# Last stage of a two-layer decoder: an early maximum over partitions, VectorE rounding, split first pieces, single last tiles

## Chip, core and metric

One core of one Trainium2 chip runs the whole program. The metric is the device time of one execution in microseconds (us). Engines are named as in the profile: PE is TensorE, DVE is VectorE, ACT is ScalarE, POOL is GpSimd, SP issues most transfers.

## What is computed

A decoder of two layers over x of shape (2, 1024, 256): attention, cross-attention and a feed-forward part in each layer, every one followed by a residual sum and a layer norm. The change touches the last feed-forward part, which quantises its activations, and one place in the first self-attention where GpSimd has nothing to do. The last part of the reference, with the weights `lpbq_dequant`ed to 4 bits in blocks of 32:

```python
def act_qdq(x):                       # 16 bits, one scale for the whole tensor
    scale = jnp.maximum(jnp.max(jnp.abs(x)) / 32767.0, 1e-12)
    return jnp.clip(jnp.round(x / scale), -32768.0, 32767.0) * scale
x = act_qdq(x)
up = act_qdq(x @ lpbq_dequant(w_up).T)
gate = act_qdq(x @ lpbq_dequant(w_gate).T)
sig = fixed_qdq_u16(jax.nn.sigmoid(gate))       # multiples of 1/65536
gate = act_qdq(gate * sig)
o = act_qdq(gate * up)
return o @ lpbq_dequant(w_down).T
...
x = _layernorm(x + _L1_ffn_ref(x, L1_ffn_w_gate, L1_ffn_w_up, L1_ffn_w_down), axis=-1)
```

Each of the five `act_qdq` needs the largest magnitude of a whole tensor before its first element can be rounded.

## The kernel before

The program is written engine by engine: one instruction list for each, in the order of the code, tied by named semaphores. An engine runs its list strictly in that order, so the place of a line in its engine's function is its place in the queue.

Tokens lie in 16 tiles of 128 (T = 16), four groups of 512 (G4 = 4). The 768 inner channels lie in six blocks of 128 (IC = 6). `X` holds tokens on partitions, `XT` the turned copy with the 256 features on partitions in two halves (KD = 2). `GF` and `UF` hold gate and up for all tokens, channels on partitions.

The last stage, in order:

1. VectorE normalises the last tiles and takes the largest magnitude of each (L1141), then of all (L1187). TensorE turns the four groups (L1475), ScalarE copies each to `XT` (L535).
2. A maximum over partitions: VectorE signals `amax`, GpSimd runs `partition_all_reduce` (L442, in `largest`), signals `gmax`, and VectorE makes the scale with three operations on one element a partition (`scale`, L1180 to L1182). This happens five times in the stage and nowhere else in the kernel.
3. VectorE rounds `XT` group by group: multiply and add MAGIC = 12582912 (L1195), subtract it (L1196), signal `xq`.
4. TensorE makes gate and then up (L1804): 48 outputs of 128 channels by 512 tokens, of two matmuls each (one for each half of `XT`), through four banks. ScalarE copies each out (L675), VectorE takes its maxima (L1185, L1206). Output 2 also waits until all four groups are in `XT`, output 0 for nine copied groups of weights (`wqT`).
5. Gate is scaled, put through the sigmoid and rounded; its magnitudes `gi` and those of up, `ui`, are multiplied for the largest product. For this ScalarE writes `ui` block by block over all 2048 tokens (L695, with one block of `gi`, L669, ahead of the fifth), and VectorE multiplies and takes the maximum (L1257), block by block behind it.
6. Down. Per tile: ScalarE scales gate and up to int16 (`f_signed`, L706 and L707, four buffers), VectorE multiplies them (`f_product`, L1264), then multiplies by the scale and adds MAGIC (`f_round`, L1278), ScalarE subtracts MAGIC (L716) and signals `f_oi`, TensorE multiplies with the down weights (L1812, six matmuls a tile). VectorE runs eight rounds ahead, then alternates: for each entry of `FINAL` it waits for the matmuls (`down_mm`), adds to the residual (L1288), takes statistics (L893, L896), runs up to four further rounds, waits for GpSimd's inverse root (L342, L344, `ln_rstd`) and normalises (L901). SP then stores the entry (L319). `FINAL` is three entries of four tiles and two of two.

In the first self-attention GpSimd adds the projection's bias to `X` (L362) and then has nothing to do until the layer norm behind it. The rounds of step 6 are:

```python
def f_round(t):
    o = UF[:, :, P * t:P * t + P]
    dve.wait_ge(sem("f_o"), t + 1)
    dve.tensor_scalar(o, o, sc[:, 34:35], MAGIC, ALU.mult, ALU.add).then_inc(sem("f_round"), 1)
    if t + 2 < T:
        f_product(t + 2)
```

Of the kernel before, what the change touches and what calls it, by code (L numbers as in the profile page):

```python
# [11 lines left out]
ACT = mybir.ActivationFunctionType  # L12
ALU = mybir.AluOpType
AX = mybir.AxisListType
MAXABS = bass.bass_isa.ReduceOp.absmax

P = 128
B, L, D = 2, 1024, 256
T = B * L // P
TB = T // B  # L20
KD = D // P
# [9 lines left out]
I1, IC = 768, 768 // P  # L31
# [7 lines left out]
MAGIC = 12582912.0  # L39
# [26 lines left out]
WQ_LAST = ((4, 5), (6, 7), (8,), ())  # L66
SI_DVE = (0, 2, 4)
G2_AT = 17
FINAL = ((0, 4), (4, 4), (8, 4), (12, 2), (14, 2))


def decoder(nc, a, out):
    w_kept = nc.dram_tensor("w_kept", (P, 18, D), F32, kind="Internal").ap()
    with ExitStack() as ctx:
        sems = {}

        def sem(name):
            if name not in sems:
                sems[name] = ctx.enter_context(nc.semaphore(name))
            return sems[name]  # L80
# [4 lines left out]
        PS = ctx.enter_context(nc.psum_tensor("banks", [P, 8, 512], F32))  # L85
# [19 lines left out]
        keep = Bump(0, 5000)  # L105
# [2 lines left out]
        ident16 = keep(P, dt=F16)  # L108
        ones = keep(1)
        qeps = keep(1)  # L110
        minus_magic = keep(1)
        gate_top = keep(IC * G4 + 4)
        gate_top16 = keep(2, dt=I16)
        expo = keep(16)
# [5 lines left out]
        xmax = keep(T)  # L120
        ec = keep(1)
        jred = keep(1)
        sc = keep(40)
# [20 lines left out]
        wdT = low3(IC, D)  # L144
# [51 lines left out]
        XT = at(24576)(KD, T * P)  # L196
# [38 lines left out]
        UF = f1(IC, T * P)  # L235
        GF = f1(IC, T * P)
        f2 = at(24576)
        ui = f2(IC, T * P, dt=I16)
        gi = f2(IC, T * P, dt=I16)
        si = [f2(T * P, dt=U16) for _ in range(2)]  # L240
        spent = Bump(5000, 5000 + 2 * KD * I1)(T * P)
# [10 lines left out]
        def bank(n, dt=F32):  # L252
            v = PS[:, n, :]
            return v if dt == F32 else v.bitcast(dt)

        block = ctx.enter_context(nc.Block())
        sgn = lambda c, o: -1.0 if (c, o) in NEGATIVE else 1.0

# [65 lines left out]
        def _(pool):  # L324
# [7 lines left out]
            pool.memset(ones, 1.0).then_inc(sem("const"), 1)  # L332
            pool.memset(qeps, QUAT_EPS / QK_UP ** 2).then_inc(sem("const"), 1)
            pool.memset(expo, -0.5).then_inc(sem("const"), 1)
            pool.memset(minus_magic, -MAGIC).then_inc(sem("magic"), 1)
            pool.memset(Gm.rearrange("p b l -> p (b l)"), 0.0).then_inc(sem("const"), 1)
            for w in range(2):
                pool.memset(VS[w].rearrange("p t h w -> p (t h w)"), 0.0).then_inc(sem("const"), 1)
# [9 lines left out]
            for t in range(T):  # L348
# [8 lines left out]
                    pool.wait_ge(sem("nrm"), t - 1)  # L357
                pool.tensor_tensor(n2[t % 2], s4[:, :, 0], s4[:, :, 1], ALU.add).then_inc(sem("n2"), 1)

            pool.wait_ge(sem("x_tr"), T)  # L360
            for g in range(G4):
                ins = pool.tensor_tensor(X[:, 4 * g:4 * g + 4, :], X[:, 4 * g:4 * g + 4, :],  # L362
                                         bq4[:, 3:4, :].to_broadcast([P, 4, D]), ALU.add)
# [90 lines left out]
        def _(act):  # L454
# [8 lines left out]
            for c in (1, 3):  # L463
                for o in range(NQ):
                    ins = act.activation(Wq4[64:128, c // 2, :, DQ * o:DQ * o + DQ], wraw[64:128, :, c ^ o, :], ACT.Copy, scale=sgn(c, o))
# [174 lines left out]
            for n in range(UX):  # L640
                g, m = n // 8, n % 8
# [29 lines left out]
            for n in range(2 * IC * G4):  # L671

                g, c = n // IC % G4, n % IC
# [4 lines left out]
                c = m // 2  # L678
# [13 lines left out]
            for c in range(IC):  # L692
                if c == 0:
                    act.wait_ge(sem("f_u_scale"), 1)
                act.activation(ui[:, c, :], UF[:, c, :], ACT.Abs, scale=sc[:, 26:27]).then_inc(sem("f_ui"), 1)  # L695
                if c == IC - 3:
                    g2_magnitude(IC - 1)

            def f_signed(t):

                if t >= 4:
                    act.wait_ge(sem("f_o"), t - 3)
                else:
                    act.wait_ge(sem("f_p"), IC)
                tile = slice(P * t, P * t + P)
                act.activation(g_signed[t % 4], GF[:, :, tile], ACT.Copy, scale=sc[:, 37:38])  # L706
                act.activation(u_signed[t % 4], UF[:, :, tile], ACT.Copy, scale=sc[:, 26:27]).then_inc(sem("f_signed"), 1)  # L707

            for t in range(4):
                f_signed(t)  # L710
            act.wait_ge(sem("magic"), 1)
            for t in range(T):

                act.wait_ge(sem("f_round"), t + 1)
                o = UF[:, :, P * t:P * t + P]
                act.activation(o, o, ACT.Identity, bias=minus_magic[:, 0:1]).then_inc(sem("f_oi"), 1)  # L716
                if t + 4 < T:
                    f_signed(t + 4)


        @block.vector
        def _(dve):
            chain = [0]

            def link(ins):

                chain[0] += 1
                ins.then_inc(sem("dve_chain"), 1)
                dve.wait_ge(sem("dve_chain"), chain[0])
# [10 lines left out]
            for c in (0, 2):  # L740
                for o in range(NQ):
                    ins = dve.tensor_scalar(Wq4[0:64, c // 2, :, DQ * o:DQ * o + DQ], wraw[0:64, :, c ^ o, :], sgn(c, o), None, ALU.mult)
            ins.then_inc(sem("quat_w"), 1)
            dve.wait_ge(sem("quat_b_in"), 16 * 4)
            for n, c in enumerate((1, 2, 3)):
                for o in range(NQ):
                    dst = bq4[:, :, DQ * o:DQ * o + DQ]
                    ins = dve.scalar_tensor_tensor(dst, braw[:, :, c ^ o, :], sgn(c, o), dst if n else braw[:, :, o, :], ALU.mult, ALU.add)
# [161 lines left out]
            for q in range(8 + 3):  # L910
# [10 lines left out]
                if 2 <= q < 8 + 2:  # L921
                    r = q - 2
                    t = TB * (r // 4) + r % 4
                    dve.wait_ge(sem("wo_mm"), r + 1)
                    dve.wait_ge(sem("x_plus_bo"), G4)
                    xv = X[:, t:t + 5:4, :]
# [263 lines left out]
            scale(10, 20, 1.0)  # L1190
            for g in range(G4):

                xt = XT[:, :, 512 * g:512 * g + 512]
                dve.wait_ge(sem("xgT"), QFF_X + g + 1)
                link(dve.tensor_scalar(xt, xt, sc[:, 22:23], MAGIC, ALU.mult, ALU.add))  # L1195
                dve.tensor_scalar(xt, xt, MAGIC, None, ALU.subtract).then_inc(sem("xq"), 1)  # L1196
            def evacuated(n):

                dve.wait_ge(sem("gu"), n + 1)
# [53 lines left out]
            dve.sem_inc(sem("f_u_scale"), 1)  # L1253
            for c in range(IC):

                dve.wait_ge(sem("f_ui"), c + 1)
                ins = dve.tensor_tensor_reduce(spent, gi[:, c, :], ui[:, c, :], 1.0, 0.0, ALU.mult, ALU.max, accum_out=xmax[:, 8 + c:9 + c])  # L1257
                link(ins)
            dve.tensor_reduce(sc[:, 6:7], xmax[:, 8:8 + IC], AX.X, ALU.max).then_inc(sem("amax"), 1)

            def f_product(t):
                o = UF[:, :, P * t:P * t + P]
                dve.wait_ge(sem("f_signed"), t + 1)
                dve.tensor_tensor(o, g_signed[t % 4], u_signed[t % 4], ALU.mult).then_inc(sem("f_o"), 1)  # L1264

            f_product(0)
            f_product(1)
            dve.wait_ge(sem("gmax"), 5)

            link(dve.tensor_scalar(sc[:, 36:37], sc[:, 30:31], sc[:, 24:25], None, ALU.mult))  # L1270
            scale(16, 33, sc[:, 36:37])
            link(dve.tensor_scalar(sc[:, 34:35], sc[:, 35:36], sc[:, 36:37], None, ALU.mult))

            def f_round(t):

                o = UF[:, :, P * t:P * t + P]
                dve.wait_ge(sem("f_o"), t + 1)
                dve.tensor_scalar(o, o, sc[:, 34:35], MAGIC, ALU.mult, ALU.add).then_inc(sem("f_round"), 1)  # L1278
                if t + 2 < T:
                    f_product(t + 2)  # L1280

# [2 lines left out]
            for i, (t, n) in enumerate(FINAL):  # L1284
                view = lambda j: X[:, t + j, :]
                xv = X[:, t:t + n, :].rearrange("p t d -> p (t d)")
                dve.wait_ge(sem("down_mm"), i + 1)
                dve.scalar_tensor_tensor(xv, PS[:, t % 8 // 2:(t % 8 + n) // 2, :].rearrange("p a b -> p (a b)"), sc[:, 33:34], xv,  # L1288
                                         ALU.mult, ALU.add).then_inc(sem("down_y"), 1)
                dve.wait_ge(sem("down_y"), i + 1)  # L1290
                stats((view, n)).then_inc(sem("ln_stat"), 1)
                for q in range(t + 8, min(t + 12, T)):
                    f_round(q)
                dve.wait_ge(sem("ln_rstd"), LN_F + i + 1)
                normalise(view, view, n).then_inc(sem("ln_f"), 1)
# [3 lines left out]
        def _(pe):  # L1299
# [494 lines left out]
            for n in range(2 * IC * G4):  # L1794

                g, c = n // IC % G4, n % IC
                if n < IC * G4 and c == 0:
                    pe.wait_ge(sem("xq"), g + 1)
                if n == 2:
                    pe.wait_ge(sem("xgT"), QFF_X + G4)  # L1800
                if n >= 4:
                    pe.wait_ge(sem("gu"), n - 3)
                for k in range(KD):
                    mm = pe.matmul(bank(2 + n % 4), (wgT if n < IC * G4 else wuT)[:, k, P * c:P * c + P], XT[:, k, 512 * g:512 * g + 512],  # L1804
                                   start=(k == 0), stop=(k == KD - 1))
                mm.then_inc(sem("gu_mm"), 1)
            for t in range(T):
                if t % 4 == 0 and t >= 8:
                    pe.wait_ge(sem("down_y"), t // 4 - 1)
                pe.wait_ge(sem("f_oi"), t + 1)  # L1810
                for c in range(IC):
                    mm = pe.matmul(PS[:, t % 8 // 2, D * (t % 2):D * (t % 2) + D], UF[:, c, P * t:P * t + P], wdT[:, c, :],  # L1812
                                   start=(c == 0), stop=(c == IC - 1))
                if t + 1 in [first + n for first, n in FINAL]:
                    mm.then_inc(sem("down_mm"), 1)
# [24 lines left out]
```

## Time and profile before

| | |
|---|---|
| median of 3 runs | 878.62 us (876.58 to 883.43) |
| the profiled execution | 880.1 us, of which the span from first to last instruction is 878.3 us |
| granted TensorE clock, mean | 0.951 |
| busy: PE, DVE, ACT, POOL | 764.4, 543.4, 553.1, 188.3 us |
| chain that ended last | PE 39%, ACT 31%, DVE 21%, issue 6% |

The chain of waits is followed back from the last instruction; "issue" is time in which an engine waited for nothing that the profile shows. A time in square brackets behind a timeline row is the idle time ahead of it and what ended it. An instruction's time runs until its result is written; the next one on the engine can start a little earlier, so work is added up here from start to start.

### The profile page before, as it was taken

To read this page: it belongs to the slowest core of one execution; us is meant where nothing else is said; L and a number is where in the kernel's file an instruction comes from. 1 tells how busy PE (TensorE), PEld (TensorE's weight loads), DVE (VectorE), ACT (ScalarE), POOL (GpSimd) and SP (SyncE) were. 2 spreads that over 40 slices of the span, in tenths; PEclk is the share of its full clock that TensorE was granted. 3 is DMA by queue.
4 is the path that set the end of the run, shared out by engine and by line. 5 is a ranking of instruction groups with operands and counts; after the bars stand their busy time and mean duration, and the time that the engine had idled before them with its cause. 6 is when DMAs were issued, how large, how long until landed. Compare 5 with 4: busy or idle time off the path is not lost.

```text
span 878.3 us, 11330 instructions
## 1 busy us (share of the span) xinstructions
PE 764.4 (87%) x4105; PEld 446.5 (51%) x4105; DVE 543.4 (62%) x1120; ACT 553.1 (63%) x941; POOL 188.3 (21%) x214
## 2 busy tenths in 40 slices
PE   4974899999999989999699999679899979994397
PEld 2642122222222228988588888346556844441286
DVE  4899334342412118869821647878977567898886
ACT  3555799999999981423221341475777533598991
POOL 1678000000000002306000402384544200000002
PEclk9997899999999999999899999889999989998599
DMA  7200000000150220202053200002000000000002
GB/s 204 91 0 1 1 1 37 1 37 1 42 188 1 70 69 1 96 1 97 1 192 114 78 1 1 0 1 72 10 28 1 1 1 0 1 0 0 1 24 72
DMA packets 23582, 33.76 MB, mean 38 GB/s; under 512 B 3074, under 2 KB 20328, under 8 KB 23400
## 3 DMA queue, kind: packets, MB, share of 16 engines
q1 hardware_dynamic: 23384, 32.92, 11.3%
q8 instruction: 33, 0.54, 0.3%
q14 instruction: 21, 0.17, 0.1%
q10 hardware_dynamic: 144, 0.13, 0.1%
HBM read 28.59 MB, written 4.46 MB: 38 GB/s over the span
## 4 chain that ended last, share of the span: by engine, by line
PE 39%; ACT 31%; DVE 21%; issue 6%; POOL 1%; SPq 1%; DMA 1%; DVEq 0%; POOLq 0%; ACTq 0%
ACT arena L518 24%; PE banks L1812 5%; PE banks L1804 5%; PE banks L1605 5%; PE banks L1593 5%; PE banks L1705 3%; PE banks L1677 2%; DVE arena L893 2%; DVE arena L901 2%; DVE arena L1185 2%; PE banks L1502 2%; DVE arena L773 1%; ACT arena L695 1%; ACT arena L681 1%; PE banks L1625 1%
## 5 line engine op out<-in xcount | busy, mean ns | idle before, releaser
L518 ACT ACTIVATE arena<-banks 128x1024 f32<-128x1024 f32 x256 | 236.3, 1060 | 10.0 <-PE banks L1352 7.5
L1366 PE MATMUL banks<-arena 128*32 128x512 f32 x1024 | 138.1, 611 | 2.3 <-ACT arena L518 0.8
L342 POOL TENSOR_SCALAR arena<-arena 128x2 f32<-128x2 f32 (+1 forms) x38 | 10.0, 263 | 474.1 <-DVE arena L896 474.1
L1352 PE MATMUL banks<-arena 64*128 64x512 f16 x512 | 89.3, 389 | 11.9 <-ACT arena L518 8.0
L1804 PE MATMUL banks<-arena 128*128 128x512 f32 x192 | 85.9, 610 | 3.8 <-DVE arena L1196 3.7
L609 ACT ACTIVATE arena<-banks,arena 128x77 f32<-128x77 f32 x256 | 58.9, 363 | 22.1 <-DVE arena L1109 22.1
L1352 PEld LDWEIGHTS banks<-arena 64*128 64x128 f16 x512 | 22.9, 93 | 95.9 <-ACT arena L518 78.1
L1812 PE MATMUL banks<-arena 128*128 128x256 f32 x192 | 44.5, 397 | 26.6 <-ACT arena L716 26.6
L1804 PEld LDWEIGHTS banks<-arena 128*128 128x128 f32 x192 | 37.4, 196 | 51.7 <-issue 48.7
L1605 PE MATMUL banks<-arena 128*128 128x256 f32 x256 | 58.1, 389 | 5.8 <-DVEq L1031 5.8
L1605 PEld LDWEIGHTS banks<-arena 128*128 128x128 f32 x256 | 49.9, 196 | 13.1 <-issue 6.2
L1593 PE MATMUL banks<-arena 128*128 128x256 f32 x256 | 56.2, 380 | 0.0
L1812 PEld LDWEIGHTS banks<-arena 128*128 128x128 f32 x192 | 38.5, 201 | 33.0 <-ACT arena L716 27.4
L421 POOL TENSOR_TENSOR arena<-arena 128x616 f32<-128x616 f32 x32 | 42.2, 1320 | 59.6 <-DVE arena L1117 59.5
L824 DVE COPY arena<-banks 128x1024 f16<-128x1024 f16 x16 | 11.0, 690 | 70.4 <-PE banks L1340 70.4
L901 DVE TENSOR_SCALAR arena<-arena 128x256 f32<-128x256 f32 x96 | 45.5, 527 | 13.1 <-POOL arena L344 13.0
L1677 PE MATMUL banks<-arena 128*128 128x308 f32 x128 | 43.1, 462 | 11.5 <-ACT arena L609 8.4
L1593 PEld LDWEIGHTS banks<-arena 128*128 128x128 f32 x256 | 48.7, 190 | 6.4
L579 ACT ACTIVATE arena<-banks,arena 128x256 f32<-128x256 f32 x64 | 26.2, 473 | 39.9 <-PE banks L1593 39.8
L850 DVE COPY arena<-banks 128x512 f32<-128x512 f32 x16 | 11.1, 691 | 64.7 <-PE banks L1366 64.7
L675 ACT ACTIVATE arena<-banks 128x512 f32<-128x512 f32 x48 | 28.1, 609 | 36.0 <-PE banks L1804 36.0
L535 ACT ACTIVATE arena<-banks 128x1024 f32<-128x1024 f32 x18 | 18.5, 1028 | 44.6 <-PE banks L1475 38.8
(221 smaller groups left out, 1407.4 us busy)
## 6 DMA issues: line engine op xcount, KB each, us to landing
arena<-in_L_ffn_w SPq DMA_DIRECT2D x16, 1024.0 KB, 7.4
w_kept<-arena SPq DMA_DIRECT2D x3, 768.0 KB, 3.3
arena<-w_kept SPq DMA_DIRECT2D x3, 768.0 KB, 5.1
arena<-in_x SPq DMA_DIRECT2D x4, 512.0 KB, 8.1
out_x<-arena SPq DMA_DIRECT2D x3, 512.0 KB, 2.9
arena<-in_L_ffn_b SPq DMA_DIRECT2D x1, 1024.0 KB, 9.0
arena<-in_L_ffn_w_gate SPq DMA_DIRECT2D x1, 768.0 KB, 7.4
arena<-in_L_ffn_w_up SPq DMA_DIRECT2D x1, 768.0 KB, 9.1
```

The lines of the kernel that those rows point to most:

```text
L421: pool.tensor_tensor(Ex[n % 4], Ex[n % 4], rdx[:, n % 4, :, None].to_broadcast([P, HC, LC]), ALU.mult).then_inc(sem("xa_w"), 1)
L518: act.activation(PT[kt % 2][:, half], PS[:, 2 * (n % 3):2 * (n % 3) + 2, :], ACT.Exp, scale=DH ** -0.5 / QK_UP ** 2).then_inc(sem("exp_don ...
L609: ins = act.activation(Ex[n % 4][:, h, :], PS[:, 2 * (n % 2) + h // 4, LC * (h % 4):LC * (h % 4) + LC], ACT.Exp, scale=-1.0, bias=mxs[:, 8 ...
L675: act.activation((GF if n < IC * G4 else UF)[:, c, 512 * g:512 * g + 512], bank(2 + n % 4), ACT.Copy).then_inc(sem("gu"), 1)
L901: ins = dve.tensor_scalar(dst(j), src(j), mv[:, at + j, 0:1], rstd[:, at + j:at + j + 1], ALU.subtract, ALU.mult)
L1352: mm = pe.matmul(bank(2 * (n % 3) + h), KT[u % 2][64 * h:64 * h + 64, P * kt:P * kt + P], QT[u % 2][64 * h:64 * h + 64, 512 * half:512 * h ...
L1366: mm = pe.matmul(PS[32 * j:32 * j + 32, 6, :], VS[w][:, kt, h, :], PT[kt % 2][:, half, h, :], start=(kt == 0), stop=(kt == TB - 1))
L1593: mm = pe.matmul(PS[:, f // 2, 256 * (f % 2):256 * (f % 2) + 256], W1r[r][:, k, P * f:P * f + P], XT[:, k, TE * P * e:TE * P * e + TE * P] ...
L1605: mm = pe.matmul(bank(4 + e % 2)[:, D * j:D * j + D], hT[e % 2][:, f, P * j:P * j + P], W2r[r][:, f, :], start=(f == 0), stop=(f == FT - 1))
L1677: mm = pe.matmul(PS[:, 2 * (n % 2) + q, 0:4 * LC], qTx[g % 2][:, k, P * j:P * j + P], Kbd[:, k, g // 2, 4 * q:4 * q + 4, :].rearrange("p h ...
L1804: mm = pe.matmul(bank(2 + n % 4), (wgT if n < IC * G4 else wuT)[:, k, P * c:P * c + P], XT[:, k, 512 * g:512 * g + 512], start=(k == 0), s ...
L1812: mm = pe.matmul(PS[:, t % 8 // 2, D * (t % 2):D * (t % 2) + D], UF[:, c, P * t:P * t + P], wdT[:, c, :], start=(c == 0), stop=(c == IC - 1))
```

## The change

- GpSimd runs one `partition_all_reduce` more in the first self-attention, behind the last tile's sums and ahead of the bias sum of L362. It reads `ones` and writes a word that nothing uses.
- `XT` of the first group is rounded in two halves, one for each matmul of output 0, and the second matmul of output 0 waits for its own half. Groups 1 to 3 are rounded whole.
- The first block of `ui` is written in two pieces, of 512 and 1536 tokens, and VectorE's product and maximum follow in two pieces.
- Subtracting MAGIC in the down part moves from ScalarE to VectorE, inside `f_round`, behind a wait for the addition. ScalarE makes `f_signed` of all tiles in a row.
- One operation on one element a partition moves ahead of the wait for the fifth maximum.
- `FINAL` ends in two entries of one tile; tile 15's output goes to a bank of its own.

```diff
-FINAL = ((0, 4), (4, 4), (8, 4), (12, 2), (14, 2))
+UI_FIRST = (slice(0, 512), slice(512, T * P))
+FINAL = ((0, 4), (4, 4), (8, 4), (12, 2), (14, 1), (15, 1))
...
+        def down_out(t, n):
+            if t == T - 1:
+                return bank(4)[:, 0:D]
+            return PS[:, 0:4, :].rearrange("p a b -> p (a b)")[:, D * (t % 8):D * (t % 8 + n)]
...
+            pool.wait_ge(sem("const"), 9)
+            pool.partition_all_reduce(sc[:, 38:39], ones, P, MAXABS).then_inc(sem("reduce_ready"), 1)
+            pool.wait_ge(sem("reduce_ready"), 1)
             pool.wait_ge(sem("x_tr"), T)
...
-                act.activation(ui[:, c, :], UF[:, c, :], ACT.Abs, scale=sc[:, 26:27]).then_inc(sem("f_ui"), 1)
+                for part in UI_FIRST if c == 0 else (slice(0, T * P),):
+                    act.activation(ui[:, c, part], UF[:, c, part], ACT.Abs, scale=sc[:, 26:27]).then_inc(sem("f_ui"), 1)
...
-            for t in range(4):
+            for t in range(T):
                 f_signed(t)
-            act.wait_ge(sem("magic"), 1)
-            for t in range(T):
-
-                act.wait_ge(sem("f_round"), t + 1)
-                o = UF[:, :, P * t:P * t + P]
-                act.activation(o, o, ACT.Identity, bias=minus_magic[:, 0:1]).then_inc(sem("f_oi"), 1)
-                if t + 4 < T:
-                    f_signed(t + 4)
...
-                link(dve.tensor_scalar(xt, xt, sc[:, 22:23], MAGIC, ALU.mult, ALU.add))
-                dve.tensor_scalar(xt, xt, MAGIC, None, ALU.subtract).then_inc(sem("xq"), 1)
+                for k in ((slice(0, 1), slice(1, 2)) if g == 0 else (slice(0, KD),)):
+                    xt = XT[:, k, 512 * g:512 * g + 512]
+                    link(dve.tensor_scalar(xt, xt, sc[:, 22:23], MAGIC, ALU.mult, ALU.add))
+                    dve.tensor_scalar(xt, xt, MAGIC, None, ALU.subtract).then_inc(sem("xq"), 1)
...
             f_product(0)
             f_product(1)
+            link(dve.tensor_scalar(sc[:, 36:37], sc[:, 30:31], sc[:, 24:25], None, ALU.mult))
             dve.wait_ge(sem("gmax"), 5)
 
-            link(dve.tensor_scalar(sc[:, 36:37], sc[:, 30:31], sc[:, 24:25], None, ALU.mult))
...
                 dve.tensor_scalar(o, o, sc[:, 34:35], MAGIC, ALU.mult, ALU.add).then_inc(sem("f_round"), 1)
+                dve.wait_ge(sem("f_round"), t + 1)
+                dve.tensor_scalar(o, o, MAGIC, None, ALU.subtract).then_inc(sem("f_oi"), 1)
                 if t + 2 < T:
                     f_product(t + 2)
...
-                    pe.wait_ge(sem("xq"), g + 1)
+                    pe.wait_ge(sem("xq"), g + 2 if g else 1)
...
                 for k in range(KD):
+                    if n == 0 and k:
+                        pe.wait_ge(sem("xq"), 2)
```

## Rows read from the trace of the kernel before

**Rows 1.** The chain that ended last, from 708 us on: start, us, what.

```profile
708.33 4.01 issue
...
714.99 44.24 PE banks L1804 x96
...
761.38 0.09 issue
...
827.53 44.52 PE banks L1812 x192
```

**Rows 2.** Timeline of POOL: start, us, engine, line, operation, shapes, count, idle before.

```profile
335.74 0.24 POOL L342 TENSOR_SCALAR arena<-arena 128x2 f32<-128x2 f32 x1 [247.70 <-DVE arena L896]
...
712.34 0.41 POOL L442 PARTITION_ALL_REDUCE arena<-arena  x1 [5.74 <-issue]
761.47 0.36 POOL L442 PARTITION_ALL_REDUCE arena<-arena  x1 [48.72 <-DVE arena L1208]
```

**Rows 3.** Line 442 alone: its other record, ns min/median/max, first and last start.

```profile
L442 POOLq MODIFY_POOL_CONFIG  x2: 7/7/7, 706.6 to 706.6; - x2
```

**Rows 4.** Timeline of DVE where the first group of XT is rounded.

```profile
713.36 0.76 DVE L1195 TENSOR_SCALAR arena<-arena 128x1024 f32<-128x1024 f32 x1
714.15 0.69 DVE L1196 TENSOR_SCALAR arena<-arena 128x1024 f32<-128x1024 f32 x1
714.75 0.75 DVE L1195 TENSOR_SCALAR arena<-arena 128x1024 f32<-128x1024 f32 x1
```

**Rows 5.** Timeline of PE: the last turned group ahead of the gate matmuls.

```profile
710.22 1.06 PE L1475 MATMUL banks<-arena 128*128 128x128 f32 x8 [0.77 <-ACT arena L535]
```

**Rows 6.** Timeline of ACT: last copy to XT, and the third gate output's copy.

```profile
711.32 1.02 ACT L535 ACTIVATE arena<-banks 128x1024 f32<-128x1024 f32 x1 [0.76 <-PE banks L1475]
...
723.20 0.60 ACT L675 ACTIVATE arena<-banks 128x512 f32<-128x512 f32 x1 [1.12 <-PE banks L1804]
```

**Rows 7.** Stretches: us; busy PE, PEld, DVE, ACT, POOL; granted clock, DMA, GB/s.

```profile
710.00:712.00 2.00, 1.06 (x8) 0.86 (x8) 0.00 (x0) 1.24 (x3) 0.00 (x0) 1.00 0.00 0
712.00:714.90 2.90, 0.00 (x0) 0.00 (x0) 1.98 (x6) 0.35 (x1) 0.41 (x1) 0.80 0.00 0
714.90:717.00 2.10, 2.01 (x3) 1.01 (x4) 2.03 (x4) 0.00 (x0) 0.00 (x0) 0.50 0.00 0
```

**Rows 8.** Timeline of DVE: the fifth of six products for the largest magnitude.

```profile
818.23 2.29 DVE L1257 CUSTOM_DVE_ANT_0 arena<-arena 128x2048 f32<-128x2048 int16 x1 [0.27 <-ACT arena L695]
```

**Rows 9.** Timeline of DVE in the down part, from the first round to the end.

```profile
825.83 0.62 DVE L1278 TENSOR_SCALAR arena<-arena 128x768 f32<-128x768 f32 x1
826.37 0.95 DVE L1264 TENSOR_TENSOR arena<-arena 128x768 f32<-128x768 int16 x1
827.24 0.61 DVE L1278 TENSOR_SCALAR arena<-arena 128x768 f32<-128x768 f32 x1
...
831.64 0.96 DVE L1264 TENSOR_TENSOR arena<-arena 128x768 f32<-128x768 int16 x1 [0.99 <-ACT arena L707]
...
842.43 1.28 DVE L1288 SCALAR_TENSOR_TENSOR arena<-banks,arena 128x1024 f32<-128x1024 f32 x1
...
845.48 0.58 DVE L1278 TENSOR_SCALAR arena<-arena 128x768 f32<-128x768 f32 x1
...
860.51 1.38 DVE L901 TENSOR_SCALAR arena<-arena 128x256 f32<-128x256 f32 x4
861.80 1.27 DVE L1288 SCALAR_TENSOR_TENSOR arena<-banks,arena 128x1024 f32<-128x1024 f32 x1
...
867.70 0.75 DVE L1288 SCALAR_TENSOR_TENSOR arena<-banks,arena 128x512 f32<-128x512 f32 x1
...
875.04 0.73 DVE L901 TENSOR_SCALAR arena<-arena 128x256 f32<-128x256 f32 x2 [1.14 <-POOL arena L344]
```

**Rows 10.** A stretch of the down part, columns as in rows 7.

```profile
842.40:861.80 19.40, 19.40 (x92) 17.12 (x91) 18.13 (x41) 17.57 (x21) 4.21 (x4) 1.00 0.08 28
```

**Rows 11.** Line 319 (the stores) by itself: from issue to landing.

```profile
DMA to landing us min/median/max: 2.1/2.9/2.9
```

More of the change, by code:

```diff
@@ L110, in decoder @@
         qeps = keep(1)
-        minus_magic = keep(1)
         gate_top = keep(IC * G4 + 4)
@@ L334, in _ @@
             pool.memset(expo, -0.5).then_inc(sem("const"), 1)
-            pool.memset(minus_magic, -MAGIC).then_inc(sem("magic"), 1)
             pool.memset(Gm.rearrange("p b l -> p (b l)"), 0.0).then_inc(sem("const"), 1)
@@ L1191, in _ @@
             for g in range(G4):
-                xt = XT[:, :, 512 * g:512 * g + 512]
                 dve.wait_ge(sem("xgT"), QFF_X + g + 1)
-                link(dve.tensor_scalar(xt, xt, sc[:, 22:23], MAGIC, ALU.mult, ALU.add))
-                dve.tensor_scalar(xt, xt, MAGIC, None, ALU.subtract).then_inc(sem("xq"), 1)
+                for k in ((slice(0, 1), slice(1, 2)) if g == 0 else (slice(0, KD),)):
+                    xt = XT[:, k, 512 * g:512 * g + 512]
+                    link(dve.tensor_scalar(xt, xt, sc[:, 22:23], MAGIC, ALU.mult, ALU.add))
+                    dve.tensor_scalar(xt, xt, MAGIC, None, ALU.subtract).then_inc(sem("xq"), 1)
             def evacuated(n):
@@ L1254, in _ @@
             for c in range(IC):
[L1256 to L1259, printed above, removed]
+                for n, part in enumerate(UI_FIRST if c == 0 else (slice(0, T * P),)):
+                    q = c + 1 if c else n
+                    dve.wait_ge(sem("f_ui"), q + 1)
+                    ins = dve.tensor_tensor_reduce(spent[:, part], gi[:, c, part], ui[:, c, part], 1.0, 0.0, ALU.mult, ALU.max, accum_out=xmax[:, 8 + q:9 + q])
+                    link(ins)
+            dve.tensor_reduce(sc[:, 6:7], xmax[:, 8:9 + IC], AX.X, ALU.max).then_inc(sem("amax"), 1)
             def f_product(t):
@@ L1287, in _ @@
                 dve.wait_ge(sem("down_mm"), i + 1)
-                dve.scalar_tensor_tensor(xv, PS[:, t % 8 // 2:(t % 8 + n) // 2, :].rearrange("p a b -> p (a b)"), sc[:, 33:34], xv,
+                dve.scalar_tensor_tensor(xv, down_out(t, n), sc[:, 33:34], xv,
                                          ALU.mult, ALU.add).then_inc(sem("down_y"), 1)
@@ L1811, in _ @@
                 for c in range(IC):
-                    mm = pe.matmul(PS[:, t % 8 // 2, D * (t % 2):D * (t % 2) + D], UF[:, c, P * t:P * t + P], wdT[:, c, :],
+                    mm = pe.matmul(down_out(t, 1), UF[:, c, P * t:P * t + P], wdT[:, c, :],
                                    start=(c == 0), stop=(c == IC - 1))
```

## The prediction

> **What bounds the kernel now.** I read the chain of waits first. In the last stage it alternates between TensorE and strings of small steps, and it holds one piece that nothing explains: 4.01 us of "issue" ahead of the first maximum over partitions; ahead of the second the same piece is 0.09 us [rows 1]. The timeline of POOL has the same hole as 5.74 us of idle time, counted from its last operation, where the later reductions follow their signal at once [rows 2]. The line taken by itself shows what lies at its start: two records that change POOL's configuration at 706.6, once in the whole program [rows 3]. So the first reduction brings something that must be loaded, and it is asked for only when POOL's queue gets there.
>
> Then the engines around that hole. TensorE turns its last group from 710.22 to 711.28 [rows 5] and starts the gate matmuls at 714.99 [rows 1]; the stretches show the granted clock at 1.00 (2.4 GHz) up to 712, falling while TensorE does nothing, and at 0.50 (1.2 GHz) when it starts again [rows 7]. Last the down part: TensorE has 44.52 us there [rows 1], but VectorE is nearly as full, 18.13 of 19.40 us between two of its group ends [rows 10], and before that it waits for ScalarE, 0.99 us at a time [rows 9].
>
> All times below are those of the profiled execution (880.1 us, span 878.3); it lies 1.5 us above the median of 878.62, which I take off at the end.
>
> **The early reduction.** It moves the load to the first self-attention. Queued behind it on POOL are the bias sums, which VectorE needs only where POOL next has work, and ahead of that POOL idles 247.70 us [rows 2]. Some 6 us more there are hidden. Uncovered they would cost those 6 us.
>
> In the last stage the reduction then starts 0.09 after VectorE's signal at 708.33, takes 0.41 [rows 2], and the three scale operations follow for 0.61 (712.75 to 713.36) [rows 2, 4]: VectorE starts to round at 709.44. Half a group is not in the trace. The same operation takes 0.76 for 1024 elements and 0.61 for 768 [rows 4, 9], so 0.15 for each 256, and 512 cost 0.47 and, for the subtraction, 0.69 less 0.28 or 0.41; with 0.03 between them the first half is ready at 710.4 (between 710.2 if half costs half, and 710.9 if it costs what the whole does). That is ahead of TensorE, which is busy until 711.28 [rows 5]. What is late next is therefore TensorE's own turning, and behind it ScalarE's last copy to XT, at 712.34 [rows 6], for which output 2 waits; two outputs of 1.72 (0.60 + 1.12) [rows 6] last longer than that. The split halves hide nothing here: whole, the group would be ready near 710.9. I count them at zero; without that cover they are worth 0.5. TensorE starts at 711.3: 3.7 us gained.
>
> The clock comes on top. 24 outputs at 1.72 make 41.3 us, and TensorE took 44.24 [rows 1, 6]: 3.0 more, of which I allow 0.3 to the last matmul's way out and 2.7 to the start at 1.2 GHz. TensorE stood still for 3.7 us ahead of it; now it goes from turning to multiplying without a gap. I take all 2.7 (bounds 0 and 3.0). Up to the scale of up, everything hangs on what came before it, so 6.4 us arrive there whole.
>
> **The first ui block in two pieces.** VectorE starts its first product earlier, by about the difference of a 512 and a 2048 piece. But it waits for ScalarE again at the fifth product, 0.27 us [rows 8], and ScalarE's string is no shorter. Zero (bounds: the fixed part of one more ScalarE operation lost, at most 0.2; 0.27 and no more gained if ScalarE were ready). The single operation ahead of the fifth `gmax` wait is zero too: VectorE comes to it only behind two products, when the reduction is over; at most one of the three scale steps, 0.2.
>
> **The down part.** VectorE's start at 825.83 stays (less 6.4). A tile now costs it the product, 0.87 (826.37 to 827.24); the addition until its result is there, 0.62 + 0.03 [rows 4, 9]; and the subtraction, from start to start 0.60 for 1024 elements (714.15 to 714.75) [rows 4], less 0.14 for 256 fewer: 0.46. Sum 1.98, against 1.41 free (0.54 + 0.87) and 2.48 where ScalarE set the pace (0.62 + 0.99 + 0.87) [rows 9]. The subtraction's bounds are 0.40 and the addition's own 0.54, so 1.92 to 2.06. The added wait holds up only the subtraction and the next product behind it; its 0.03 is counted. ScalarE did three operations of one size in those 2.48; the two that it keeps need 1.65 a tile and stay ahead of 1.98 through four buffers. TensorE gets its first tile at 827.1, 0.4 sooner, and would end at 871.6 [rows 1]; it needs up to 2.8 a tile (44.52 / 16) and never waits for VectorE's 1.98.
>
> Now walk VectorE's queue. Eight rounds, 15.84: 841.67; tiles 0 to 3 leave TensorE just before (871.6 less twelve of some 2.6, 840.4 or a little later), so nothing waits yet. Finish group 0 up to its statistics, 3.05 (842.43 to 845.48): 844.72. Four rounds, 7.92: 852.64. Normalise, 1.29 (860.51 to 861.80), and group 1, 3.05: 856.98. The last four rounds hold two products, 6.2: 863.2. Normalise: 864.5. Group 2 thus starts 2.7 later than the 861.80 of before: sixteen tiles at 0.57 more are 9.1, and six waits for ScalarE (of which one is shown) give 1.07 each back, 6.4. TensorE is no bound here: tiles 8 to 11 end near 861 (871.6 less four).
>
> From there each entry is done to its end before the next begins. Group 2 takes 5.90 (861.80 to 867.70): 870.4. The pair takes 3.6 [rows 1, 9]: 874.0. A single tile: add 0.51 (from 1.28 and 0.75 for four and two), statistics 0.47 and 0.19, POOL's root 0.98 (1.14 less one column), normalise 0.33: 2.47, where half a pair would be 1.8 and a whole one 3.6. Two singles, the last to its end: 879.0, against 875.77 (875.04 + 0.73) [rows 9]. TensorE ended at 871.6. So VectorE ends the program, 3.2 late. The last store is half as long; stores land after 2.1 to 2.9 [rows 11], I take 0.4 off (0 to 0.8). Loss 2.8, with the bounds 1.0 and 5.5.
>
> The Trainium skill, "Perfetto Trace Analysis", section Optimizing Scalar/DVE Operations, speaks against this part: with VectorE saturated, work should rather go to ScalarE. The stretch of 18.13 busy us in 19.40 agrees [rows 10], the waits of 0.99 ahead of it do not [rows 9]. By the rule alone all 9.1 would stand at the end, 881.4; that is the last rival below.
>
> **Sum.** 880.1 - 6.4 + 2.8 = 876.5; on the median, 878.62 - 3.6 = 875.0.
>
> **Rivals.**
> - *The down part loses nothing.* For it: VectorE waited six times for ScalarE, and I may have the subtraction too dear. Against it: the four entries behind group 2's start need 5.9 + 3.6 + 2.5 + 2.5 one after the other, longer than TensorE's last four tiles. At best the end stands as before, less 0.4 of the store: -6.8, 871.8. Chance 0.15.
> - *The clock is not won.* For it: TensorE's turning is itself broken by waits [rows 5]. Against: the clock stood at 1.00 through it [rows 7]. Gain 3.7 only: 877.7. Chance 0.10.
> - *The load is paid again, and the kernel is slower.* Place: POOL, ahead of the reduction at 708.33. What the early call brought may be gone after 600 us of other POOL work, or the configuration may be changed again. For it: in the trace no other POOL operation stands between two reductions, so that it stays is not shown. Against: POOL's ordinary operations run behind the fifth reduction without any such record [rows 3]. Then only the half group is won, 0.5, and the down part's 2.8 stands: +2.3, 880.9. It decides once the reduction starts more than about 3 us behind its signal: the clock is lost by then, and what is left of the start no longer pays for the down part. Chance 0.11.
> - *VectorE gets nothing back* where it waited, because a tile costs more than the sum of its parts, 2.4 and not 1.98: sixteen tiles add 6.4, 881.4. Against it: where VectorE didn't wait, its tile took just its parts, 1.41 [rows 9]. Chance 0.06.
>
> On the load rival: the Trainium skill, "GPSIMD Engine Reference", section Instruction dispatch, gives the first call of a freshly loaded kernel a load of about 6 us with no instruction to show for it. The 5.74 here agree, and by that rule the second call has none, which is the forecast; read as "after each return from other work" it is the rival's 880.9.
>
> **How the numbers follow.** The forecast has 0.58: 875.0, by its own bounds 873 to 877. The range reaches from the first rival to the slower two, and a little past them for the scatter of a median of few runs: 870.0 to 881.5. More than 1% (8.8 us, about what a measurement of this kernel can tell from no change) is beyond the rivals on either side; a clock won elsewhere or a long disturbed run remains. Faster 0.09, within 0.87, slower 0.04.
>
> **What would show it.** Right: two configuration records near 78 us, none at 706; the first reduction of the stage 0.1 behind L1187; TensorE at its gate matmuls from 711.3 at 2.4 GHz, gate over near 752.5; six products ending where ScalarE lets them; rounds every 1.98 us; ScalarE done early; the last matmul some 7 us ahead of VectorE's last operation, and VectorE waiting only for POOL's roots at the end. Wrong: a new hole ahead of the second reduction, a granted clock of 0.50 behind 711, TensorE or ScalarE ahead of a round, or an end set by the last matmul.

## The result, and the profile after

Over 20 runs each the changed kernel takes 875.2 us (873.8 to 880.01) and the kernel before 879.0; the ratio is 0.9958 with a 95% interval from 0.9946 to 0.9969, so 2.7 to 4.7 us less. The forecast was 875.0. The number agrees, the way to it does not: the hole ahead of the first reduction is still there, and a gain of about the same size has come from a place where the prediction counted nothing.

The chain of waits of the changed kernel shows it first (start, us, what):

```profile
701.32 4.12 issue
...
707.56 43.15 PE banks L1811 x96
...
752.86 0.09 issue
...
870.53 0.41 DVE arena L901
```

4.12 us of issue ahead of the first reduction of the stage, as the 4.01 of [rows 1]. The timeline of POOL has the idle time too, now three times:

```profile
81.08 0.47 POOL L365 PARTITION_ALL_REDUCE arena<-arena  x1 [5.52 <-issue]
89.12 9.34 POOL L369 TENSOR_TENSOR arena<-arena 128x1024 f32<-128x1024 f32 x4 [7.58 <-issue]
...
705.44 0.41 POOL L449 PARTITION_ALL_REDUCE arena<-arena  x1 [5.86 <-issue]
```

Ahead of the early reduction (L365), behind it ahead of the bias sums (L369, which was L362), and again at 705. Each of these lines taken by itself has its own pair of configuration records (last fields: first and last start):

```profile
L365 POOLq MODIFY_POOL_CONFIG  x2: 8/8/8, 75.5 to 75.5; - x2
...
L369 POOLq MODIFY_POOL_CONFIG  x2: 83/83/83, 81.5 to 81.5; - x2
...
L449 POOLq MODIFY_POOL_CONFIG  x2: 6/6/6, 699.8 to 699.8; - x2
...
L346 POOLq MODIFY_POOL_CONFIG  x2: 83/83/83, 815.8 to 815.8; - x2
```

So the configuration changes at every turn from ordinary operations to the reduction and back, and where GpSimd has work queued behind the turn it stands idle for 5.5 to 7.6 us. I call that wait the load. The kernel before already held a sign of the way back, on a line that the prediction didn't look at, the root's addition behind the fifth reduction:

```profile
L342 POOLq MODIFY_POOL_CONFIG  x2: 83/83/83, 824.1 to 824.1; - x2
```

Where the time went, from the two traces, in the stretches between events that both kernels have:

| stretch, ends in the timelines | before | after | difference |
|---|---|---|---|
| start to the first exponential of self-attention | 79.60 | 77.42 | -2.2 |
| to the first product of cross-attention (L1109) | 477.30 | 470.78 | -6.5 |
| to the largest magnitude of x (L1187) | 151.25 | 152.94 | +1.7 |
| to the first gate matmul | 6.84 | 6.42 | -0.4 |
| to the first round of the down part | 110.84 | 109.99 | -0.9 |
| to the end of the last normalising | 49.94 | 53.39 | +3.4 |
| to the end of the span | 2.53 | 2.16 | -0.4 |

The first and the third difference can't be put down to the change. In the thirteen profiles of this study the first exponential starts anywhere from 77.4 to 82.3, and the third stretch takes 151.3 to 151.6 or 152.6 to 153.3, with either kernel's code in it. The second is new, and has its place in some 15 us. Timeline of DVE in the kernel before:

```profile
78.52 2.07 DVE L775 TENSOR_TENSOR arena<-arena 128x512 f32<-128x512 f32 x1
80.52 2.57 DVE L786 CAST arena<-arena 128x512 f16<-128x512 f32 x1
83.12 2.72 DVE L787 TENSOR_TENSOR arena<-arena 128x512 f16<-128x512 f32 x1
85.94 0.95 DVE L773 RECIPROCAL arena<-arena 128x128 f32<-128x128 f32 x1
86.93 1.66 DVE L775 TENSOR_TENSOR arena<-arena 128x512 f32<-128x512 f32 x1
```

its timeline of POOL beside that:

```profile
77.71 10.33 POOL L362 TENSOR_TENSOR arena<-arena 128x1024 f32<-128x1024 f32 x4
```

and of DVE in the changed one, the same operations:

```profile
76.34 0.69 DVE L775 TENSOR_TENSOR arena<-arena 128x512 f32<-128x512 f32 x1
76.94 0.42 DVE L786 CAST arena<-arena 128x512 f16<-128x512 f32 x1
77.40 0.69 DVE L787 TENSOR_TENSOR arena<-arena 128x512 f16<-128x512 f32 x1
78.19 0.95 DVE L773 RECIPROCAL arena<-arena 128x128 f32<-128x128 f32 x1
79.18 0.69 DVE L775 TENSOR_TENSOR arena<-arena 128x512 f32<-128x512 f32 x1
```

In the kernel before, GpSimd's four long bias sums run while VectorE splits the last tiles of q and k, and four of its operations take 9.0 us instead of 2.5 (the reciprocal, with one input, takes 0.95 in both). The copies behind them feed TensorE's scores, and ScalarE's exponentials wait. Timelines of ACT, before and after:

```profile
92.69 1.02 ACT L518 ACTIVATE arena<-banks 128x1024 f32<-128x1024 f32 x1 [7.49 <-PE banks L1352]
```

```profile
83.98 1.02 ACT L525 ACTIVATE arena<-banks 128x1024 f32<-128x1024 f32 x1 [0.97 <-PE banks L1357]
```

7.49 us against 0.97: that is the 6.5, and VectorE's four operations lost as much. The early reduction with its two loads holds the sums back from 77.7 to 89.1 us, behind the splits. The Trainium skill, "GPSIMD Engine Reference", section 1 Specifications, says that the two engines share their SBUF interfaces and contend where VectorE has two SBUF inputs or runs in a two-port mode. The trace agrees as far as it reaches: three of the four slow operations (L775 twice, L787) have two SBUF inputs, and the unslowed reciprocal has one. The cast (L786) has one as well, and no trace here shows in which mode it runs.

In the last stage the granted clock falls to 0.50 again, here some 0.8 us behind the first gate matmul (707.56) and in the kernel before ahead of it. Stretches of the changed kernel, columns as in [rows 7]:

```profile
706.00:707.50 1.50, 0.00 (x0) 0.00 (x0) 1.36 (x6) 0.00 (x0) 0.00 (x0) 1.00 0.00 0
707.50:709.00 1.50, 1.44 (x3) 0.88 (x4) 1.43 (x4) 0.00 (x0) 0.00 (x0) 0.80 0.00 0
709.00:711.00 2.00, 2.00 (x3) 0.67 (x2) 1.97 (x4) 0.48 (x1) 0.00 (x0) 0.50 0.00 0
```

In quarter-us slices the clock stands at 0.50 for 3.4 us behind the first gate matmul here, for 5.6 in the kernel before and for 2.8 to 6.1 in the other seven profiles with the hole, so the difference is scatter; by it the gate matmuls take 43.15 us against 44.24.

The down part is what the walk along VectorE's queue said. Timeline of DVE after:

```profile
817.55 0.62 DVE L1281 TENSOR_SCALAR arena<-arena 128x768 f32<-128x768 f32 x1
818.20 0.56 DVE L1283 TENSOR_SCALAR arena<-arena 128x768 f32<-128x768 f32 x1
818.68 0.95 DVE L1267 TENSOR_TENSOR arena<-arena 128x768 f32<-128x768 int16 x1
819.55 0.62 DVE L1281 TENSOR_SCALAR arena<-arena 128x768 f32<-128x768 f32 x1
...
856.33 1.28 DVE L1293 SCALAR_TENSOR_TENSOR arena<-banks,arena 128x1024 f32<-128x1024 f32 x1
...
865.87 0.48 DVE L1293 SCALAR_TENSOR_TENSOR arena<-banks,arena 128x256 f32<-128x256 f32 x1
...
868.37 0.48 DVE L1293 SCALAR_TENSOR_TENSOR arena<-banks,arena 128x256 f32<-128x256 f32 x1
...
870.53 0.41 DVE L901 TENSOR_SCALAR arena<-arena 128x256 f32<-128x256 f32 x1 [1.00 <-POOL arena L348]
```

One tile costs 2.00 (817.55 to 819.55; 1.98 was forecast), group 2 starts 38.8 behind the first round (before 36.0, [rows 9]), a single tile takes 2.50 (865.87 to 868.37; 2.47), and at the end VectorE waits for GpSimd's root.

### The profile page after: what moved, and what is told of

Its sections match the earlier page's. It is cut to its first block, busy times and chain, and to the rows that moved or that the text cites. A ratio compares the mean times of both kernels' runs of the same rounds, so it can differ in the third digit from the quotient of the medians.

```text
span 873.1 us, 11345 instructions
## 1 busy us (share of the span) xinstructions
PE 764.0 (88%) x4105; PEld 445.6 (51%) x4105; DVE 546.3 (63%) x1141; ACT 540.9 (62%) x926; POOL 188.2 (22%) x216
## 4 chain that ended last, share of the span: by engine, by line
PE 34%; ACT 30%; DVE 27%; issue 7%; POOL 1%; SPq 1%; DMA 1%; DVEq 0%; POOLq 0%; ACTq 0%
ACT arena L525 25%; PE banks L1610 5%; PE banks L1811 5%; PE banks L1598 5%; PE banks L1710 3%; DVE arena L893 3%; PE banks L1682 2%; DVE arena L901 2%; DVE arena L1185 2%; PE banks L1507 2%; DVE arena L1267 2%; DVE arena L773 1%; ACT arena L688 1%; PE banks L1694 1%; PE banks L1630 1%
## 5 line engine op out<-in xcount | busy, mean ns | idle before, releaser
L346 POOL TENSOR_SCALAR arena<-arena 128x2 f32<-128x2 f32 (+2 forms) x39 | 10.3, 265 | 458.4 <-DVE arena L896 458.4
L542 ACT ACTIVATE arena<-banks 128x1024 f32<-128x1024 f32 x18 | 18.5, 1030 | 44.6 <-PE banks L1480 38.8
```

## The experiments

Ratios are to the kernel before, run on the same chip in the same rounds. Each kernel starts from the kernel before or the changed one, as said.

**The early reduction alone** (kernel before plus these lines):

```diff
+            pool.wait_ge(sem("const"), 9)
+            pool.partition_all_reduce(sc[:, 38:39], ones, P, MAXABS).then_inc(sem("reduce_ready"), 1)
+            pool.wait_ge(sem("reduce_ready"), 1)
             pool.wait_ge(sem("x_tr"), T)
```

> The kernel before with the early reduction alone. Sums theory (the reduction helps only because it holds the bias sums of L362 back until VectorE has split its last q and k tiles): about 6.5 us faster than before, 872.5; the 4 us of issue ahead of the second reduction stay, and VectorE's splits behind 77 us take 0.69, 0.42 and 0.69 us instead of 2.07, 2.57 and 2.72. Load theory (the prediction's: the load is taken out of the last stage): the hole ahead of the reduction at 708 is gone and the gate matmuls start 3.7 us after nothing, 872.6 as well, so the trace and not the time tells them apart. Noise theory (the profile of before was an unlucky one at 80 us): 878 to 879.

Measured 870.95, ratio 0.9905 (0.9882 to 0.9929). The hole stays, in its chain of waits:

```profile
699.62 4.01 issue
```

VectorE's splits take 0.69, 0.42 and 0.69, and the stretch from the first exponential to L1109 takes 469.2. The load theory is out; the reduction works in self-attention.

**The changed kernel without it.**

```diff
-            pool.wait_ge(sem("const"), 9)
-            pool.partition_all_reduce(sc[:, 38:39], ones, P, MAXABS).then_inc(sem("reduce_ready"), 1)
-            pool.wait_ge(sem("reduce_ready"), 1)
```

> The changed kernel without the early reduction. Sums theory: it loses the 6.5 us that the sums' place gave, and keeps the loss of the down part (3.1) and the small gains at the gate (about 1.5): 880.5 to 882, slower than the kernel before. If the early reduction is worth nothing: 875.2, as the changed kernel.

Measured 882.0, ratio 1.0029 (1.0012 to 1.0046): slower than before. All else in the change together costs some 2.6 us (1.1 to 4.0 by the interval), and the early reduction carries the gain.

**Is it the reduction, or only when the sums run?** First the kernel before with the sums behind VectorE's last split:

```diff
+            pool.wait_ge(sem("qk_lo"), T)
             pool.wait_ge(sem("x_tr"), T)
```

> The kernel before with no early reduction; the bias sums of L362 wait for VectorE's last split (qk_lo) instead. Sums theory: about 6.5 us faster than before, 872.5, the same as with the reduction alone, and VectorE's splits back to 0.69, 0.42 and 0.69 us. Theory that the reduction or its load does something of its own: no gain, 879, and the difference to the run with the reduction alone is its worth.

Measured 880.72, ratio 1.0013 (0.9996 to 1.003): no gain, as the theory of the reduction itself had it. But the trace shows the sums landing on the next thing that VectorE had to do. Timeline of DVE:

```profile
84.56 9.29 DVE L806 COPY arena<-arena 128x256 f16<-128x256 f16 x4
```

and of POOL:

```profile
84.54 9.23 POOL L363 TENSOR_TENSOR arena<-arena 128x1024 f32<-128x1024 f32 x4 [6.52 <-DVE arena L788]
```

The splits are fast again, but four copies for the scores take 9.29 us in place of 0.63, about as long as the four sums beside them. So the place was wrong and the question open. A second try waited for the count of copied units:

```diff
+            pool.wait_ge(sem("vs"), 1)
             pool.wait_ge(sem("x_tr"), T)
```

> The kernel before, no early reduction; the bias sums of L362 wait until VectorE has also made the first unit's copies for the scores (vs), so that they fall into its idle time between the first and the second unit. Sums theory, mended (GpSimd's long sums slow whatever VectorE does beside them, and it matters ahead of the first scores): 870 to 871, the same as the early reduction alone. Theory that the reduction itself is worth something: 879, as with the sums merely moved behind the splits.

Measured 879.13, ratio 1.0014 (1.0 to 1.0029), and this edit did nothing: the first unit is copied long before, and in its trace the sums start where they always did.

```profile
75.64 10.33 POOL L363 TENSOR_TENSOR arena<-arena 128x1024 f32<-128x1024 f32 x4
```

The third waits for the second unit (`vs` at 2):

> The kernel before, no early reduction, the bias sums of L362 held until VectorE has made the copies of the second attention unit (vs at 2; the wait at 1 let them go as early as before, since that unit is copied long ahead). The sums then start near 84, when VectorE waits for TensorE and ScalarE. Sums theory: 870.5 to 871.5, the same as the early reduction alone. Theory that the reduction itself is worth something: 879.

Measured 872.39, ratio 0.9925 (0.9904 to 0.9945), with no reduction in self-attention at all. Timeline of POOL:

```profile
84.20 9.33 POOL L363 TENSOR_TENSOR arena<-arena 128x1024 f32<-128x1024 f32 x4 [8.06 <-DVE arena L815]
```

of DVE:

```profile
80.37 0.42 DVE L787 CAST arena<-arena 128x512 f16<-128x512 f32 x1
...
82.68 0.64 DVE L806 COPY arena<-arena 128x256 f16<-128x256 f16 x4
```

and of ACT:

```profile
84.57 1.02 ACT L519 ACTIVATE arena<-banks 128x1024 f32<-128x1024 f32 x1 [0.97 <-PE banks L1353]
```

Splits and copies are both undisturbed, ScalarE waits 0.97, and the stretch to L1109 takes 470.8, as in the changed kernel. The sums' time is the whole of it; the reduction was a delay. (The two ratios' intervals overlap, so nothing beyond that is shown for the reduction.)

**What the forecast gain would be if the load were really gone.** GpSimd's last ordinary operations ahead of the stage are the inverse roots of the last two half groups; here ScalarE and VectorE make them, so the load can start one group earlier:

```diff
-            for half in range(2):
-                ln_power(LN_E + 3 + half, 2, 2 * half)
...
+                act.activation(veps[:, 2 * half:2 * half + 2], mv[:, 2 * half:2 * half + 2, 1], ACT.Sqrt, bias=lneps).then_inc(sem("ln_eps"), 1)
...
+                dve.reciprocal(rstd[:, 2 * half:2 * half + 2], veps[:, 2 * half:2 * half + 2]).then_inc(sem("ln_rstd"), 1)
```

> The kernel before with the inverse roots of the last two half groups ahead of the last stage made by ScalarE (square root) and VectorE (reciprocal), so that GpSimd has no ordinary operation between 693.5 us and the first reduction. If the load is asked for when GpSimd's queue reaches the first reduction behind an ordinary operation, it now starts at 693.5 and is over near 699.3: the reduction follows its signal by 0.1 us, TensorE starts the gate matmuls at its last turned group (711.3, perhaps 0.3 later for ScalarE's root) at 2.4 GHz, and the kernel gains the 6.4 us that the prediction gave to this, 872.5. If the load starts only with the signal: no gain, 879. If the clock is not won: 3.7 us, 875.2.

Measured 873.9, ratio 0.9932 (0.9908 to 0.9956). The reduction's line by itself:

```profile
L442 POOLq MODIFY_POOL_CONFIG  x2: 11/11/11, 694.8 to 694.8; - x2
```

its place in the timeline of POOL:

```profile
710.12 0.41 POOL L442 PARTITION_ALL_REDUCE arena<-arena  x1 [15.32 <-DVE arena L1197]
```

ScalarE's copy of the first output in the timeline of ACT:

```profile
714.76 0.60 ACT L683 ACTIVATE arena<-banks 128x512 f32<-128x512 f32 x1 [1.15 <-PE banks L1814]
```

and two stretches, columns as in [rows 7]:

```profile
712.00:714.00 2.00, 1.78 (x9) 0.99 (x7) 1.97 (x4) 1.03 (x1) 0.00 (x0) 1.00 0.00 0
714.00:716.00 2.00, 2.00 (x6) 0.91 (x5) 1.97 (x4) 0.60 (x1) 0.00 (x0) 1.00 0.00 0
```

The load is asked for at 694.8 and over when VectorE signals. From L1187 to the first gate matmul it is 2.96 instead of 6.84 (3.9 gained; 3.7 forecast), TensorE runs at 2.4 GHz from its first output, and from there to the first round it is 108.1 instead of 110.8 (2.8; 2.7 forecast). The 110.8 is one draw of the slow clock's scatter: the nine profiles with the hole have 109.5 to 111.3 here, so the gain is 1.4 to 3.2. 0.4 is lost ahead of L1187, where a reciprocal now stands in VectorE's way.

**The down part taken apart.** The changed kernel with its last two tiles as one pair:

```diff
-FINAL = ((0, 4), (4, 4), (8, 4), (12, 2), (14, 1), (15, 1))
+FINAL = ((0, 4), (4, 4), (8, 4), (12, 2), (14, 2))
```

> The changed kernel with its last two tiles as one pair again (in one bank, one store). The prediction's walk: two singles take 5.0 from start to end and a pair 3.7, the store gives 0.4 back, so the pair is 0.9 to 1.0 faster than the changed kernel: 874.2. If single tiles help by starting earlier, as they would if TensorE set the end: up to 1 us slower, 876.2.

and with MAGIC also subtracted on ScalarE again, as before:

> The changed kernel with the pair and with MAGIC subtracted on ScalarE again, the down part as before. The prediction's walk: VectorE's rounding costs 1.9 to 2.2 more on top of the singles, so this is about 3.0 faster than the changed kernel: 872.1. If VectorE's rounding costs nothing, it is as the changed kernel with the pair, 874.2.

Measured 874.02, ratio 0.9955 (0.9939 to 0.9971), and 872.03, ratio 0.9937 (0.9923 to 0.9952). Against 0.9958 for the whole change neither step is clear of the intervals by time alone. The traces scatter less in this part: from the first round to the last normalising's end the nine profiles with the down part of before have 49.2 to 50.0, and both with the whole of the new one 53.39. One profile of each step: singles and VectorE's rounding 53.39, a pair and VectorE's rounding 52.02, a pair and ScalarE's rounding 49.38. So the singles cost 1.4 and give 0.4 back in the last store, and the rounding costs 2.1 to 2.8 against that range (2.6 against 49.38).

**Both gains without the losses.** First the roots moved together with the sums' wait that did nothing:

> The kernel before with the sums behind the first unit's copies and with the roots of the last two half groups on ScalarE: both gains at once and none of the losses. If they are independent: 8.5 and 5.5 off 879.4, 865.4. If the sums' gain is partly the reduction's: 871 to 873.5.

Measured 873.84, ratio 0.9942 (0.9928 to 0.9956), and it stands for the roots alone a second time. Then with the sums at the right place (`vs` at 2):

> That and the roots of the last two half groups on ScalarE. Sums theory, gains independent: 870.9 less 5.3, 865.6. If one gain eats the other: 870 to 871.

Measured 866.38, ratio 0.9855 (0.9835 to 0.9876): the two gains add, and this beats both kernels. Last, that with VectorE rounding the first eight tiles alone:

```diff
+                if t < 8:
+                    dve.wait_ge(sem("f_round"), t + 1)
+                    dve.tensor_scalar(o, o, MAGIC, None, ALU.subtract).then_inc(sem("f_oi"), 1)
```

> That and MAGIC subtracted on VectorE for the first eight tiles alone, where VectorE waits for ScalarE, and on ScalarE for the last eight, where VectorE is full. By the prediction's walk group 0 is finished 0.8 sooner and group 2 can start when TensorE is done with it: 0.4 to 0.8 faster than the run without, 865.0. If VectorE's rounding costs wherever it stands: 1 us slower, 866.6.

Measured 867.19, ratio 0.9858 (0.9837 to 0.9879): no gain seen, though by time alone neither expectation is decided. In the traces VectorE comes to groups 0 and 2 0.65 and 0.76 sooner after the first round, as the walk said, but the last pair waits for TensorE. Timeline of DVE:

```profile
861.61 0.75 DVE L1302 SCALAR_TENSOR_TENSOR arena<-banks,arena 128x512 f32<-128x512 f32 x1 [0.74 <-PE banks L1826]
```

TensorE's down matmuls took 44.43 us here and 43.36 without. They began at a granted clock of 0.50 in both, which lasted some 5 us here and some 3 without. So in this profile VectorE's queue was no longer the end; what the edit is worth when that stretch is equally long is not shown.

## Why the number was right and the reason was not

- **The load, wrong.** The step that failed is "It moves the load to the first self-attention": the load stayed in the last stage, 5.86 us of idle time ahead of the first reduction there. The step rested on "two records ... once in the whole program" [rows 3] and on "POOL's ordinary operations run behind the fifth reduction without any such record". Both were read from line 442 alone; the return to ordinary operations has its pair of records on the line of the operation that follows, L342, and its wait was hidden in the 20 us that GpSimd had nothing to do there. The rival had it: the load is paid again. The 6.4 us came to 0.4 from the start and 1.1 from a shorter stretch at the slow clock, which is scatter; the rest of the gate's stretch is unchanged but for 0.2 lost to the ui pieces. The Trainium skill's "GPSIMD Engine Reference", section Instruction dispatch, speaks of about 6 us at the first call of a freshly loaded kernel. The size agrees with the 5.5 to 5.9 us towards the reduction; that each change of kind costs it anew, with 6.7 to 7.6 us on the way back, is what these traces show.
- **The bias sums, wrong.** The step was "Queued behind it on POOL are the bias sums ... Some 6 us more there are hidden". That they are not late is right. That they could be too early was not asked: VectorE's operations beside them were two to six times slower, and the prediction looked at who waits for the sums, not at who runs beside them. Worth 6.5 us, and nowhere in the sum.
- **These two errors nearly cancel, and that the number was met is luck**: of 6.4 counted only the start's 0.4 came by the change, and 6.5 came that was not counted. (The two profiles lie 5.2 apart and the medians 3.8, so the cancelling is known to about 1 us and no closer.) Without the second, the load rival's 880.9 would have been the time; the changed kernel without the early reduction measured 882.0.
- **The down part, right in place and size.** 2.8 was forecast, 3.1 came (3.4 to the last normalising, 0.4 back in the store). 1.98 a tile was 2.00, the singles' 1.3 was 1.4, the store's 0.4 was 0.4. ScalarE stayed ahead and TensorE waited for nothing, as said.
- **The two small splits, right.** With the hole there, the half group is worth what was named for that case: 0.5 forecast, 0.4 in the profiles. From the last step of up's scale to the maximum of the products the ui pieces cost 0.2 (806.32 to 822.90 before, 797.84 to 814.61 after), the bound of the zero.
- **The price of the load, right by its own experiment.** With the load out of the way 3.9 came where 3.7 was forecast, and from the clock 2.8 (1.4 to 3.2 with its scatter) where 2.7 was.

## What to carry to other kernels

Ask of a delayed operation not only who waits for it but who runs beside it: beside GpSimd's sums over 1024 elements VectorE's operations took two to fifteen times as long here, and moving the sums cost one semaphore wait. Look for a suspected load on every line that could hold one, and in both directions, before counting its removal. And where a forecast is met, check its steps in the trace: here the same total came from two terms of which neither was right.

## What the runs showed of the hardware

- GpSimd's configuration changes at each turn between ordinary operations and the reduction: 5.5 to 5.9 us from its last operation on the way there, 6.7 to 7.6 on the way back (four profiles), and the request goes out when its queue gets there, ahead of the wait for the data (694.8 for a reduction at 710.1).
- Beside GpSimd's two-input sums a VectorE cast of 512 elements took 2.57 instead of 0.42, and four copies of 256 16-bit elements 9.29 instead of 0.63, each as long as one sum (the first 2.40 beside a sum of 2.34); the one-input reciprocal was not slowed. Beside VectorE's splits the four sums took 10.33 instead of the 9.34 behind them.
- The cold start of the gate matmuls scatters by itself: the third output is copied 6.8 to 8.5 us behind the first matmul in each of the nine profiles with the hole, and 5.4 in each of the four without.
